# Expert tiles of two sizes, 256 and 128 rows, in place of one

### What is the reference?

```python
logits = xf @ Wg                              # N x 8
topw, topi = jax.lax.top_k(logits, 2)
topw = softmax(topw)
gu = einsum('nd,edh->enh', xf, Wgu) + bgu     # 128 -> 512
g, u = split(gu, 2)
h = silu(g) * u
eo = einsum('enh,ehd->end', h, Wd) + bd       # 256 -> 128
out = einsum('end,ne->nd', eo, comb)          # comb holds topw at topi
```

### Which lines change?

Tiles come in two sizes, 256 rows (wide) and 128 (narrow), interleaved within each group. Every expert's rows are counted in units of 128; pairs of units go to wide tiles, in order, until the fixed number of wide tiles is used, and the rest to narrow ones. Worked out from the formulas in the diff, the numbers are:

| group | tiles before | units of 128 rows before | wide after | narrow after | units after |
|---|---|---|---|---|---|
| 0 | 21 | 42 | 10 | 15 | 35 |
| 1 | 35 | 70 | 24 | 14 | 62 |
| 2 | 35 | 70 | 24 | 15 | 63 |
| 3 | 23 | 46 | 12 | 15 | 39 |
| all | 114 | 228 | 70 | 59 | 199 |

Every operation of a narrow tile has half the columns; its weights are loaded whole. The table of tiles has 26 counted steps on VectorE in place of 11, and the places of the results are found among 16 edges in place of 8. The padding behind each expert's rows is 128 rows in place of 256. The halves of the tiles are spread over the slots by their size, and the last group has 39 slots in place of 46.

```diff
-SHIFT = 8
+SHIFT = 7
...
-KT = [(2 * n + E * (SLOT - 1)) // SLOT for n in NTOK]
+UNITS = [(2 * n + E * (P - 1)) // P for n in NTOK]
+WIDE = [-(-(-(-2 * n // P) - E) // 2) for n in NTOK]
+NARROW = [u - 2 * b for u, b in zip(UNITS, WIDE)]
+KT = [a + b for a, b in zip(WIDE, NARROW)]
...
+def kinds(g):
+
+    a, b, out_ = 0, 0, []
+    while a < WIDE[g] or b < NARROW[g]:
+        if b >= NARROW[g] or (a < WIDE[g] and a * NARROW[g] <= b * WIDE[g]):
+            out_.append((SUB, a))
+            a += 1
+        else:
+            out_.append((1, b))
+            b += 1
+    return out_
...
-TILE_TO = TILE_FROM[1:] + [TILE_FROM[-1] + 2 * KT[-1]]
+TILE_TO = TILE_FROM[1:] + [TILE_FROM[-1] + UNITS[-1]]
...
+def spread_by_size(g):
+
+    done, out_ = 0, []
+    for k in range(TILE0[g], TILE0[g + 1]):
+        for t in range(HT):
+            out_.append((TILE_FROM[g] + done * (TILE_TO[g] - TILE_FROM[g]) // (HT * UNITS[g]), (k, t)))
+            done += subs(k)
+    return out_
...
 def pad(g):
...
-                    sp.dma_start(xbuf[bass.ds(row, SLOT), :].rearrange("(p s) d -> p s d", s=SUB),
-                                 zero_rows[:, :].rearrange("p (s d) -> p s d", s=SUB)).then_inc(W.padded, 16)
+                    sp.dma_start(xbuf[bass.ds(row, P), :], zero_rows[:, 0:D]).then_inc(W.padded, 16)
...
 def load_tile(k):
...
-                sp.dma_start(xrow[k % NX].rearrange("p (s d) -> p s d", s=SUB),
-                             xbuf[bass.ds(row, SLOT), :].rearrange("(p s) d -> p s d", s=SUB)).then_inc(xrow_in[k % NX], 16)
+                sp.dma_start(xrow[k % NX][:, 0:subs(k) * D].rearrange("p (s d) -> p s d", s=subs(k)),
+                             xbuf[bass.ds(row, cols(k)), :].rearrange("(p s) d -> p s d", s=subs(k))).then_inc(xrow_in[k % NX], 16)
                 wait(sp, W.y_row_ok, k - NW + 1)
                 sp.dma_start(wts[k % NW][:, :], wall[bass.ds(e, 1), :, :].rearrange("o p c -> (o p) c")
                              ).then_inc(wts_in[k % NW], 16)
...
 (first product)
-                    last = mm(gu_ps[q % 3][:, half * SLOT:(half + 1) * SLOT], wts[k % NW][:, c0:c0 + P], xT[k % 2], True, True)
+                    last = mm(gu_ps[q % 3][:, half * SLOT:half * SLOT + cols(k)], wts[k % NW][:, c0:c0 + P], xT[k % 2][:, 0:cols(k)], True, True)
 (second product)
-                for s in range(SUB):
+                for s in range(subs(k)):
 (ScalarE and VectorE between them)
-                nc.scalar.activation(sil[q % 3], gu_ps[q % 3][:, 0:SLOT], ACT.Silu,
+                nc.scalar.activation(sil[q % 3][:, 0:cols(k)], gu_ps[q % 3][:, 0:cols(k)], ACT.Silu,
...
-                V.scalar_tensor_tensor(hid[q % 4], gu_ps[q % 3][:, SLOT:2 * SLOT], wts[k % NW][:, W_B + HT + t:W_B + HT + t + 1],
-                                       sil[q % 3], ALU.add, ALU.mult).then_inc(W.h_ok, 1)
+                V.scalar_tensor_tensor(hid[q % 4][:, 0:cols(k)], gu_ps[q % 3][:, SLOT:SLOT + cols(k)],
+                                       wts[k % NW][:, W_B + HT + t:W_B + HT + t + 1], sil[q % 3][:, 0:cols(k)], ALU.add, ALU.mult).then_inc(W.h_ok, 1)
```

More of the change, by code:

```diff
@@ L99, in tile_group, with subs, cols, table_at @@
     return next(g for g in range(len(GROUPS)) if k < TILE0[g + 1])
-def table_at(k):
-    g = tile_group(k)
-    return g * 2 * QUAD * -(-KMAX // QUAD) + k - TILE0[g]
+def kinds(g):
[8 more added lines that the diff above has]
+    return out_
+KINDS = [kind for g in range(len(GROUPS)) for kind in kinds(g)]
+PART = QUAD * -(-KMAX // QUAD)
+def subs(k):
+    return KINDS[k][0]
+def cols(k):
+    return KINDS[k][0] * P
+def table_at(g, wide, row):
+    return ((g * 2 + (0 if wide else 1)) * 2 + row) * PART
+def result_row(k):
+    s, j = KINDS[k]
+    return j * SLOT if s == SUB else WIDE[tile_group(k)] * SLOT + j * P
 def first_of_group(k):
@@ L202, in by_slot @@
     return out
-UNITS_AT = by_slot([p for g in range(len(GROUPS)) for p in spread(
-    [(k, t) for k in range(TILE0[g], TILE0[g + 1]) for t in range(HT)], TILE_FROM[g], TILE_TO[g])])
+def spread_by_size(g):
[5 more added lines that the diff above has]
+    return out_
+UNITS_AT = by_slot([p for g in range(len(GROUPS)) for p in spread_by_size(g)])
 OPENS_AT = by_slot([(TILE_FROM[g] - 2, g) for g in range(len(GROUPS))])
@@ L254, in program @@
     xbuf = nc.dram_tensor("xbuf", (ROW0[-1], D), F32, kind="Internal").ap()
-    ybuf = [nc.dram_tensor(f"ybuf{g}", (KT[g] * SLOT, D), F32, kind="Internal").ap() for g in range(len(GROUPS))]
+    ybuf = [nc.dram_tensor(f"ybuf{g}", (UNITS[g] * P, D), F32, kind="Internal").ap() for g in range(len(GROUPS))]
     with ctx:
@@ L353, in program @@
         ypos = sb("ypos", [P, CHUNKS * W4 * 2], I32)
-        above = sb("above", [P, 2 * GROUP_POS * E])
+        above = sb("above", [P, 2 * GROUP_POS * 2 * E])
         shift_f = sb("shift_f", [P, GROUP_POS])
[L356 to L362, removed]
+        edge_f = sb("edge_f", [P, 2 * E])
+        base_f = sb("base_f", [P, 2 * E])
+        step_f = sb("step_f", [P, 2 * E])
+        need_i = sb("need_i", [P, 3 * E], I32)
+        need_f = sb("need_f", [P, 2 * E])
+        wide_f = sb("wide_f", [P, E + 1])
+        wide_end = sb("wide_end", [P, E + 1])
+        slim_f = sb("slim_f", [P, E])
+        slim_end = sb("slim_end", [P, E + 1])
+        skip_f = sb("skip_f", [1, 3 * E])
+        past = sb("past", [1, 4 * KMAX * E])
+        row_f = sb("row_f", [1, 2 * KMAX])
+        tile_e = sb("tile_e", [1, 2 * KMAX])
+        table = sb("table", [1, len(GROUPS) * 4 * PART], I32)
         pad_row = sb("pad_row", [1, len(GROUPS) * E], I32)
@@ L534, in look_up @@
             def look_up(k):
-                g = tile_group(k)
-                q = (k - TILE0[g]) % QUAD
+                g, (sub, j) = tile_group(k), KINDS[k]
+                wide, q = sub == SUB, j % QUAD
                 if q == 0:
[L539 to L543, removed]
+                    m = min(QUAD, (WIDE[g] if wide else NARROW[g]) - j)
+                    for row, top_ in ((0, E - 1), (1, ROW0[g + 1] - cols(k))):
+                        c = table_at(g, wide, row) + j
+                        known[wide, row] = nc.values_load_multi_w_load_instructions(
+                            table[0:1, c:c + m], engines=[sp.engine], min_val=ROW0[g] if row else 0,
                             max_val=top_, skip_runtime_bounds_check_because=inside)[1]
-                return known[False][q], known[True][q]
+                return known[wide, 0][q], known[wide, 1][q]
             def pad(g):
@@ L976, in _ @@
                 nc.gpsimd.iota(off_i[:, g * E:(g + 1) * E], [[CAP[g], E]], base=ROW0[g], channel_multiplier=0).then_inc(W.index, 1)
[L977 to L978 removed]
+                for kind, step in enumerate((SLOT, P)):
+                    c = (1 + 2 * g + kind) * KMAX
+                    nc.gpsimd.iota(tile_i[:, c:c + KMAX], [[step, KMAX]], base=ROW0[g], channel_multiplier=0).then_inc(W.index, 1)
             nc.gpsimd.iota(tile_i[:, 0:KMAX], [[1, KMAX]], base=0, channel_multiplier=0).then_inc(W.index, 1)
@@ L1107, in _ @@
                 V.memset(v[:, :], 0.0).then_inc(W.seen_zero, 1)
-            dve.wait_ge(W.index, 2 * len(GROUPS) + 2)
+            for v in (wide_f, wide_end, slim_end):
+                V.memset(v[:, :], 0.0).then_inc(W.ends_zero, 1)
+            dve.wait_ge(W.index, 3 * len(GROUPS) + 2)
             V.tensor_scalar(tri_r[:, :], after_i[:, :], 0.0, None, ALU.is_gt).then_inc(W.tri_ok, 1)
@@ L1380, in tile_table @@
             def tile_table(g):
[L1382 to L1385, removed]
+                p = P
+                done = TABLE_STEPS * g
+                step = W.table_step
                 dve.wait_ge(W.count_ok, g + 1)
+                dve.wait_ge(W.ends_zero, 3)
+                wait(dve, W.ypos_ok, g)
                 V.tensor_tensor(pad_row[:, g * E:(g + 1) * E], mx_ps[0:1, 64:64 + E], off_f[0:1, g * E:(g + 1) * E],
@@ L1394, in tile_table @@
[L1394 to L1399, removed]
@@ L1406, in tile_table @@
[L1406 to L1412, removed]
+                V.tensor_scalar(need_i[0:p, 0:E], mx_ps[0:p, 64:64 + E], float(P - 1), None, ALU.add).then_inc(step, 1)
@@ new lines, in tile_table @@
+                dve.wait_ge(step, done + 1)
+                V.tensor_scalar(need_i[0:p, E:2 * E], need_i[0:p, 0:E], SHIFT, None, ALU.logical_shift_right).then_inc(step, 1)
+                V.tensor_scalar(need_i[0:p, 2 * E:3 * E], need_i[0:p, 0:E], SHIFT + 1, None, ALU.logical_shift_right).then_inc(step, 1)
+                dve.wait_ge(step, done + 3)
+                V.tensor_copy(need_f[0:p, :], need_i[0:p, E:3 * E]).then_inc(step, 1)
+                dve.wait_ge(step, done + 4)
+                V.tensor_tensor_scan(wide_end[0:p, 1:E + 1], one[0:p, :].to_broadcast([p, E]), need_f[0:p, E:2 * E], 0.0,
+                                     ALU.mult, ALU.add).then_inc(step, 1)
@@ new lines, in tile_table @@
+                dve.wait_ge(step, done + 5)
```

(61 more changed lines are left out.)

64 lines of the change are left out of this document (31 added, 33 removed).

### What did one profiled run look like?

The page is one execution under the profiler, slowest core; times in us unless marked ns, Lnnn a source line. Parts: engine busy times, 40 slices in busy tenths (PEclk is TensorE's granted clock), DMA queues, the critical chain, the costliest instruction groups (busy, mean ns, idle before and its releaser), DMA issues. The chain is left out here.

```text
span 871.8 us, 12251 instructions
## 1 busy us (share of the span) xinstructions
PE 587.1 (67%) x3221; PEld 513.2 (59%) x3221; DVE 462.7 (53%) x1838; ACT 235.7 (27%) x576; POOL 474.6 (54%) x504
## 2 busy tenths in 40 slices
PE   3772587739879777998898978785762870938500
PEld 3671477638767666887687867674651750737400
DVE  4767686566556664776667745453442430524422
ACT  3420232114233422443344324141211220312200
POOL 5413476366675553677767636747474067153174
PEclk9995557658878867999889889898895995878855
DMA  7296000225644435576776557575574662647422
GB/s 147 74 299 144 14 26 22 64 92 170 177 149 140 133 118 187 158 226 203 207 208 192 186 195 238 160 227 163 167 210 117 193 211 54 181 158 220 132 75 60
DMA packets 85130, 132.93 MB, mean 152 GB/s; under 512 B 14818, under 2 KB 58330, under 8 KB 85062
## 3 DMA queue, kind: packets, MB, share of 16 engines
q1 hardware_dynamic: 73062, 109.39, 42.8%
q0 software_dynamic: 11520, 22.35, 8.7%
q10 hardware_dynamic: 480, 0.41, 0.3%
HBM read 92.01 MB, written 43.75 MB: 156 GB/s over the span
## 5 line engine op out<-in xcount | busy, mean ns | idle before, releaser
L1491 DVE SCALAR_TENSOR_TENSOR space<-gu,wts,space 128x256 f32<-128x256 f32 x228 | 108.6, 481 | 289.9 <-ACT space L947 117.3
L619 PE MATMUL gu<-space,wts 128*128 128x256 f32 x912 | 257.8, 426 | 0.5 <-DVE space L1491 0.5
L1065 POOL DMA_INDIRECT gat<-ybuf,ypos x180 | 176.9, 983 | 140.5 <-issue 78.1
L1051 POOL DMA_INDIRECT xbuf<-x,pos x180 | 184.9, 1027 | 102.2 <-issue 54.8
L947 ACT ACTIVATE space<-gu,wts 128x256 f32<-128x256 f32 x228 | 107.5, 473 | 412.2 <-PE gu L619 235.7
L619 PEld LDWEIGHTS gu<-space,wts 128*128 128x128 f32 x912 | 184.3, 216 | 24.4 <-DVE space L1491 0.9
L619 PEld LDWEIGHTS dn<-wts,space 128*128 128x128 f32 x912 | 130.1, 209 | 39.0 <-DVE space L1491 19.6
L619 PE MATMUL dn<-wts,space 128*128 128x128 f32 x912 | 134.6, 295 | 22.7 <-DVE space L1491 12.3
L791 PE MATMUL xTp<-cst,space 128*128 128x128 f32 x228 | 50.8, 308 | 104.1 <-ACT space L941 62.4
L791 PEld LDWEIGHTS xTp<-cst,space 128*128 128x128 f32 x228 | 29.3, 157 | 114.3 <-issue 89.5
L993 POOL TENSOR_TENSOR rs<-ve,nhalf 128x4 f32<-128x4 f32 (+2 forms) x39 | 41.4, 1060 | 33.7 <-DVE ve L1288 32.7
(11 more groups left out here) (190 smaller groups left out, 687.0 us busy)
## 6 DMA issues: line engine op xcount, KB each, us to landing
wts<-wall SPq DMA_DIRECT2D x114, 450.0 KB
space<-xbuf SPq DMA_DIRECT2D x114, 128.0 KB
ybuf<-space SPq DMA_DIRECT2D x114, 128.0 KB
xt<-in_txt_dram SPq DMA_DIRECT2D x16, 256.0 KB
xbuf<-zero_rows SPq DMA_DIRECT2D x4, 1024.0 KB, 11.3
xbuf<-zero_rows SPq DMA_DIRECT2D x32, 128.0 KB
out_dram<-gat SPq DMA_DIRECT2D x16, 256.0 KB
xbuf<-x,pos POOLq DMA_INDIRECT x180
```

Source lines behind the costliest of these rows:

```text
L619: return nc.tensor.matmul(o, l, r, start=a, stop=z_)
L1051: nc.gpsimd.indirect_dma_start(out=xbuf, out_offset=bass.IndirectOffsetOnAxis(pos[0:p, c:c + 1], 0), in_=x2[n % NX2][0:p, m // 2 * D:(m // ...
L1065: nc.gpsimd.indirect_dma_start(out=gat[b][0:p, (k * W4 + j) * D:(k * W4 + j + 1) * D], out_offset=None, in_=ybuf[g], in_offset=bass.Indire ...
L1491: V.scalar_tensor_tensor(hid[q % 4], gu_ps[q % 3][:, SLOT:2 * SLOT], wts[k % NW][:, W_B + HT + t:W_B + HT + t + 1], sil[q % 3], ALU.add, A ...
```

### How fast was the old version?

| what | before |
|---|---|
| median of 3 runs | 873.64 us (868.47 to 876.93) |
| profiled execution | 873.63 us, span 871.8 us |
| mean granted TensorE clock | 0.804 |
| TensorE busy | 587.1 us (67%) |
| VectorE busy | 462.7 us (53%) |
| ScalarE busy | 235.7 us (27%) |
| GpSimd busy | 474.6 us (54%) |
| DMA | 132.93 MB, mean 152 GB/s |

### Did it help?

The kernel now needs 2.5% more time.

The changed kernel takes 896.33 us (887.9 to 903.56, 10 runs) against 874.67 us (867.61 to 880.77, 10 runs) for the kernel before on the same chip: a ratio of 1.0247, 95% interval 1.0198 to 1.0297. That is 21.6 us lost, where 18 us were to be won. The profiled execution's span went from 871.8 to 891.2 us, and the mean granted TensorE clock from 0.804 to 0.771. Over all executions the median of that clock is 0.793 before (13 executions beside the experiments, 0.782 to 0.798) and 0.761 after (12, 0.744 to 0.773), so both profiled executions lie some 0.01 above the median of their kernel, and their difference is the usual one.

The account below looks back on a forecast made before the run. TensorE was taken to lead the order of work between about 200 and 820 us. Terms: 5 + 23 saved, less 5 for VectorE bookkeeping and 5 for weight loads, 18 us faster, giving 856 us, range 838 to 876 us.

Parts of the forecast that it names:

- Step 1: TensorE's 29 fewer halves of tiles: 5 us saved by seven in the last group, 23 us by the other 22.
- Step 2: 15 more loads of 450 KB of weights, 114 to 129 tiles: 5 us exposed, total bytes staying nearly level.
- Step 3: VectorE's longer table and wider operations in places of results: some 4 us per group, 5 us in all exposed.
- Step 4: Behind the last tile: the tail of 32 gathers stays as it is.
- The strongest way to the other side: All 59 narrow tiles expose 0.85 us of weight loading: 50 us beside 41 saved, about 886 us; slower by over 1%: 0.16.

### Why was the prediction wrong?

It forecast 856 us, 18 us faster, with a range of 838 to 876 us; the changed kernel takes 896.3 us, 21.6 us slower. TensorE's durations had been read well, and what a duration is worth wrongly.

**The main cause.** The time did not follow the rows alone: the same rows cut into more and smaller tiles take longer, and the change cut them into 129 tiles where 114 stood. With 102 tiles of 256 rows, nearly as few rows as the changed kernel has (204 halves of 128 rows against 199) and nothing cut, the kernel took 859.4 us, 12.8 us less than before and 34 us less than the changed kernel. Of these 34 us the longer table of tiles makes 8 to 12 us; the other 22 to 26 us are what is left for the cutting into 27 more tiles. So fewer rows gave 12.8 us, and the cutting and the table took 34 us. What came with the cutting besides, the halves spread over the slots by size and a shorter padding, is in these 22 to 26 us and was not run apart.

The other road leads to the same sum. As many tiles as the changed kernel has, all of 256 rows, take 918.2 us, 43.3 us more than the 114 of before. The table adds 8 to 12 us, and halving 59 of the tiles then gives back 30 to 34 us, 0.5 to 0.6 us each, though each half is 1.4 us of TensorE. The last term is what the measurements leave for it.

**Step 1, the gain from fewer rows (5 + 23 us): right in sign, nearly twice too large.** With 102 tiles of 256 rows in place of 114, 24 halves fewer and nothing cut, the kernel took 12.8 us less; at the prediction's rate it would have been 23. The prediction priced the halves at TensorE's duration and took a share off for its holes and for the latency that a shorter tile hides less of. What it left out is that TensorE, given less to do, idled more and was granted a slower clock. Length less busy time and the clock in the window over all tiles are from one execution of each kernel, the last column but one is the clock over the whole program in all executions:

| kernel | length us | TensorE busy | idle | clock | clock, all executions: median (lowest to highest) | ratio |
|---|---|---|---|---|---|---|
| before, 114 wide | 630 | 473.7 | 156.3 | 0.85 | 0.793 (0.782 to 0.798) | 1 |
| 102 wide | 619 | 453.3 | 165.7 | 0.80 | 0.771 (0.764 to 0.783) | 0.9853 |
| 129 wide | 680 | 516.6 | 163.4 | 0.85 | 0.807 (0.802 to 0.810) | 1.0495 |
| changed, 70 wide and 59 narrow | 647 | 459.5 | 187.5 | 0.80 | 0.761 (0.744 to 0.773) | 1.0247 |
| changed, first product of the narrow ones twice | 674 | 502.8 | 171.2 | 0.82 | 0.785 (0.776 to 0.799) | 1.0508 |

The changed kernel has 29 halves or 41 us less work at full clock, but is busy only 14 us less: 27 us came back as slower matmuls. The same 128x256 matmul of the first product took 426 ns on the mean before and 458 ns after (count, then busy us and mean ns of one, then idle before):

```profile
L619 PE MATMUL gu<-space,wts 128*128 128x256 f32 x912 | 257.8, 426 | 0.5 <-DVE space L1491 0.5
```

```profile
L673 PE MATMUL gu<-space,wts 128*128 128x256 f32 x560 | 174.8, 458 | 3.1 <-DVE space L1587 3.1
```

With 102 wide tiles 14 us came back the same way (34 us of work, 20 us of busy time), though that execution's clock was lower than usual. And when 53 us of first products were added to the changed kernel, it took only 23 us more: the mean clock rose and 16 us of idle time vanished. So taking work away from the kernel before, or giving it back to the changed one, moved the time by about 0.4 us for each us of TensorE's work. Beyond the load of the kernel before it was different: the 42 us of work in 15 more wide tiles cost 43 us, with a clock that stayed at 0.85 in the window. The clock has two levels, 1.2 and 2.4 GHz, and it was at the full one throughout 349 to 430 us of the kernel before, where TensorE was busy 71.9 of 81 us; in nearly the same stretch of the changed kernel it was busy 69.6 of 83 us and the mean was 0.94:

```profile
349.00:430.00 81.00, 71.86 (x437) 63.01 (x436) 57.66 (x243) 35.65 (x92) 60.65 (x63) 1.00 0.69 200
```

```profile
347.00:430.00 83.00, 69.63 (x426) 61.91 (x424) 53.03 (x237) 34.78 (x98) 59.18 (x62) 0.94 0.65 191
```

The Trainium skill, "TensorE: Matmul & The Clock Gate", Part 1, says of this gate: "the default state is throttled, and activity releases the throttle." By that rule the trace agrees: behind the last tile, with no matmul at all, the granted clock is 0.53 in both kernels.

**Step 2, the price of 15 more tiles (5 us): far too low; this is the step that turned the sign.** Beside a share of the discount in step 1, the prediction saw in a further tile only a further load of weights. Set against 102 wide tiles of nearly the same rows, the changed kernel is 34 us slower; less the longer table, cutting the rows into 27 more tiles costs 22 to 26 us, more than four times the 5 us. The 34 us show mainly as idle time of TensorE, 187.5 us against 165.7. Loads were indeed cheap: with 384 KB left out of each of 56 small tiles' loads the kernel took 888.4 us, 4 us less by the ratios.

A part of the reason stands in the rows: a tile of half the rows is no half for the engines around TensorE. Shapes kept apart, the changed kernel's steps between the two products and the bias step are (count, then busy us and mean ns of one, then idle before):

```profile
L1587 DVE SCALAR_TENSOR_TENSOR space<-gu,wts,space 128x256 f32<-128x256 f32 x140 | 67.3, 481 | 180.9 <-ACT space L1001 75.5 <-PE gu L673 73.1 <-remote 19.0
L1001 ACT ACTIVATE space<-gu,wts 128x256 f32<-128x256 f32 x140 | 66.2, 473 | 247.5 <-PE gu L673 191.7 <-issue 31.6 <-remote 23.6
...
L1001 ACT ACTIVATE space<-gu,wts 128x128 f32<-128x128 f32 x118 | 43.3, 368 | 177.7 <-PE gu L673 86.5 <-remote 72.9 <-issue 17.9
L1587 DVE SCALAR_TENSOR_TENSOR space<-gu,wts,space 128x128 f32<-128x128 f32 x118 | 40.9, 347 | 116.7 <-ACT space L1001 55.4 <-PE gu L673 30.2 <-remote 24.9
L1596 DVE TENSOR_TENSOR space<-dn,wts 128x256 f32<-128x256 f32 x70 | 29.1, 415 | 3.5 <-PE dn L673 3.5
...
L1596 DVE TENSOR_TENSOR space<-dn,wts 128x128 f32<-128x128 f32 x59 | 16.6, 281 | 0.6 <-PE dn L673 0.4
```

VectorE's 481 ns fall only to 347 and 415 to 281, and ScalarE's 473 only to 368, while the matmul beside them falls from 216 to 112 ns. So for 12.7% fewer rows VectorE's two steps of the tiles together went only from 155.9 us (108.6 and 47.3, the same two groups in the kernel before) to 153.9 us. That this makes the 22 to 26 us is argued, not shown.

The Trainium skill, "Perfetto Trace Analysis", section "DVE / Act Engine Instruction", says that ScalarE and VectorE operations on SBUF are slower than specified by "a fixed cost per instruction, so the ratio is largest for small operands". The operations here read one input from PSUM as well, and they agree with it: half the columns took 134 ns off in both of VectorE's steps, less than a third of their duration.

Which wait makes up the 22 to 26 us stays open. Two candidates were removed, and neither was it: late rows (with six buffers for rows and weights in place of five, and loads four tiles ahead, the changed kernel took 891.5 us, a ratio of 1.0232 for 1.0247, though the waits for rows fell from 38 to 20 us), and late weights (above). A third is not settled, the turn over ScalarE and VectorE between the two products. With the second product half a tile later, and the deeper rings, the changed kernel took 894.9 us, no less, though TensorE's waits for the hidden values all but went; but the same deferral cost the kernel before 13 us, and a gain of that size could hide behind such a cost.

**Step 3, the longer table (5 us exposed of 16): too low.** The same kind of work added to the kernel before cost 12.0 us, for 20.8 us more in VectorE's steps of table and places; the change's own 14.1 us are then worth 8 us, an estimate. The amount was forecast well (16 us); its exposed share was taken at a third, and was nearer 0.6. VectorE's order is fixed, so a tile's step that stands behind a table waits for it; that the 12 us arise this way was not measured.

**Step 4, the tail: right.** The 52 us behind the last tile stayed.

**The strongest way to the other side** was named as late weights, every small tile exposing its 450 KB, for about 886 us (its terms, 50 - 41 + 5 on 874, come to 888). The time came out on that side, 10 us beyond it, but by another road: DMA moved 175 GB/s over the tiles, below the 178 of before, and lighter loads bought 4 us. The wait of 5.07 us up to 555.3 us that it leaned on was no late load. It ended at ScalarE's step for a tile whose first product TensorE had run with the same weights from 551.11 to 553.00 us:

```profile
551.11 1.89 PE L619 MATMUL gu<-space,wts 128*128 128x256 f32 x8
...
555.32 0.47 ACT L947 ACTIVATE space<-gu,wts 128x256 f32<-128x256 f32 x1 [4.65 <-remote]
```

### What carries over to other kernels?

Before a saving on the busiest engine is counted at its duration, ask what paces the stretch: here TensorE was busy 91 of 100 us, and a microsecond of its work taken away was still worth only about 0.4, while one added in full tiles cost 1.0. A price measured in one direction need not hold in the other. Cutting padding by smaller tiles buys rows with tiles; measure both prices first, by a run with fewer tiles of the old size and one with as many as the new plan has. Bookkeeping put on another engine's fixed order can be paid for in good part, here nearly 0.6 of it, even if that engine's mean load is 53%.

### What did the runs show of the hardware?

Less work for TensorE went with a slower clock. With 24 halves of tiles less, the mean granted clock of the whole program fell from 0.793 to 0.771 (medians of 13 and 4 executions); with 53 us of work added to the changed kernel it rose from 0.761 to 0.785 (12 and 4 executions). So idle time and clock took up much of what each of these changes had saved or added. Fifteen more wide tiles raised it too, from 0.794 to 0.807 (7 and 4 executions), and yet cost their full price.

While GpSimd issued gathers one behind the other, the other engines' instructions came late. In the kernel before it issued them about every 1.26 us from 699.55 to 740.1 us:

```profile
739.16 0.95 POOL L1065 DMA_INDIRECT gat<-ybuf,ypos  x1 [0.30 <-issue]
759.58 1.04 POOL L1065 DMA_INDIRECT gat<-ybuf,ypos  x1 [19.47 <-DMA out_dram<-gat]
```

TensorE ran the first product of a tile from 711.18 to 713.07 us. ScalarE finished with the tile before in its step at 715.70 us, but began on this one only at 741.61 us, after an idle time that the profile gives to nothing:

```profile
711.18 1.89 PE L619 MATMUL gu<-space,wts 128*128 128x256 f32 x8
...
715.70 0.47 ACT L947 ACTIVATE space<-gu,wts 128x256 f32<-128x256 f32 x1 [4.91 <-remote]
...
741.61 0.47 ACT L947 ACTIVATE space<-gu,wts 128x256 f32<-128x256 f32 x1 [25.44 <-issue]
```

VectorE, which needs ScalarE's result, and TensorE followed within 1 us. A hole of the same kind, 17 to 20 us of TensorE, ends 4 to 6 us after a run of gathers in both kernels (at 670.9 us before, the run having ended at 666.5 us, and at 690.7 us after, the run having ended at 684.6 us). These holes are in the kernels before and after alike and so don't explain their difference. That the gathers cause them was not tried.
